# Batch 0's last attention rows go straight to the joint rows; turns, output projection and additions one unit earlier

**Trace summary.** The page is one execution under the profiler, slowest core; times in us unless marked ns, Lnnn a source line. Parts: engine busy times, 40 slices in busy tenths (PEclk is TensorE's granted clock), DMA queues, the critical chain, the costliest instruction groups (busy, mean ns, idle before and its releaser), DMA issues.

```text
span 561.1 us, 10165 instructions
## 1 busy us (share of the span) xinstructions
PE 504.4 (90%) x2770; PEld 310.0 (55%) x2770; DVE 378.4 (67%) x1083; ACT 305.8 (55%) x755; POOL 251.6 (45%) x428
## 2 busy tenths in 40 slices
PE   1999789999989999999979889999888889999990
PEld 1546345544544554544534544454343778999990
DVE  6351677778758878878847786887773566555652
ACT  2723143855844854854843584475585645666650
POOL 7334045336325436436415423635652036776541
PEclk9975575999989999999989999999999889999996
DMA  5059934733842763743750742375527001334113
GB/s 176 19 111 311 297 106 96 188 96 88 190 106 52 170 162 69 180 89 83 171 133 9 176 109 58 72 160 170 203 49 196 8 20 49 106 111 123 49 53 126
DMA packets 43462, 66.52 MB, mean 119 GB/s; under 512 B 14928, under 2 KB 27472, under 8 KB 43184
## 3 DMA queue, kind: packets, MB, share of 16 engines
q1 hardware_dynamic: 40400, 60.59, 42.1%
q0 software_dynamic: 2496, 5.15, 2.8%
q10 hardware_dynamic: 512, 0.13, 0.1%
HBM read 26.10 MB, written 16.99 MB: 77 GB/s over the span
## 4 chain that ended last, share of the span: by engine, by line
PE 69%; DVE 11%; DMA 6%; issue 5%; SPq 4%; ACT 3%; POOL 1%; ACTq 0%; DVEq 0%; POOLq 0%
PE bank L1452 14%; PE bank L1487 12%; PE bank L1473 11%; PE bank L1380 6%; PE bank L1688 5%; DVE m L1059 3%; DVE bank L1064 3%; PE bank L1680 3%; SPq L473 2%; PE bank L1384 2%; DMA stack<-mrow 2%; PE bank L1667 2%; DMA stack<-content 1%; PE bank L1673 1%; PE bank L1670 1%
## 5 line engine op out<-in xcount | busy, mean ns | idle before, releaser
L829 ACT ACTIVATE probs<-bank 128x512 f32<-128x512 f32 (+3 forms) x384 | 172.1, 492 | 136.2 <-PE bank L1473 134.2
L1452 PE MATMUL bank<-stack 120*128 120x512 f32 (+2 forms) x384 | 152.9, 409 | 11.5 <-DVE m L1064 5.5
L1473 PE MATMUL bank<-stack 121*128 121x512 f32 (+2 forms) x384 | 152.5, 427 | 5.5 <-DMA stack<-mrow 2.8
L696 POOL TENSOR_SCALAR_AFFINE_SELECT probs<-probs 128x128 f32<-128x128 f32 x256 | 73.2, 297 | 141.0 <-ACT probs L829 138.6
L1452 PEld LDWEIGHTS bank<-stack 120*128 120x128 f32 x384 | 75.4, 198 | 93.1 <-DVE m L1064 39.9
L1473 PEld LDWEIGHTS bank<-stack 121*128 121x128 f32 x384 | 72.0, 195 | 53.4 <-ACT probs L829 33.1
L1059 DVE TENSOR_REDUCE m<-bank 128x1 f32<-128x512 f32 x128 | 88.2, 689 | 18.6 <-PE bank L1452 17.9
L1064 DVE CUSTOM_DVE_ANT_0 bank<-bank,mask,m 128x128 f32<-128x128 f32 (+3 forms) x128 | 71.2, 556 | 19.8 <-PE bank L1452 10.4
L1064 DVE CUSTOM_DVE_ANT_0 bank<-bank,mask 128x128 f32<-128x128 f32 (+3 forms) x128 | 62.4, 505 | 29.4 <-PE bank L1452 28.3
L1487 PE MATMUL bank<-probs,vals 128*9 128x512 f32 (+3 forms) x768 | 80.0, 489 | 0.0
L1305 DVE TENSOR_TENSOR hid<-bank,sg 128x352 f32<-128x352 f32 x46 | 24.1, 524 | 33.0 <-ACT sg L950 30.5
(11 more groups left out here) (173 smaller groups left out, 714.0 us busy)
## 6 DMA issues: line engine op xcount, KB each, us to landing
stack<-rot_kh SPq DMA_DIRECT2D x64, 128.0 KB, 2.4
stack<-rot_qh SPq DMA_DIRECT2D x64, 128.0 KB, 2.4
stack<-content SPq DMA_DIRECT2D x16, 384.0 KB
stack<-rot_kl SPq DMA_DIRECT2D x32, 128.0 KB, 2.4
content<-probs SPq DMA_DIRECT2D x8, 512.0 KB, 5.3
stack<-rot_ql SPq DMA_DIRECT2D x32, 128.0 KB, 2.5
gu_in<-gate_up SPq DMA_DIRECT2D x8, 352.0 KB, 6.9
slot_x<-empty SPq DMA_DIRECT2D x4, 520.0 KB, 5.0
```

Source lines behind the costliest of these rows:

```text
L696: pool.affine_select(out=tri_p, in_=tri_p, compare_op=ALU.is_ge, fill=0.0, base=0, pattern=[[1, P]], channel_multiplier=-1).then_inc(maske ...
L829: act.activation(probs[c][:, j, p_off(c, kt):p_off(c, kt) + width], ST[n % len(ST)][:, at:at + width], ACT.Exp, scale=SCALE).then_inc(exp_ ...
L1452: pe.matmul(MX[n % len(MX)][:, 0:width], qs[p][0:QK, j, q0:q0 + P], ks[p][0:QK, j, k0:k0 + width], start=True, stop=True).then_inc(mx_done, 1)
L1473: pe.matmul(ST[n % len(ST)][:, 0:width], ks[p][0:QK + 1, j, P * kt:P * kt + P], qs[p][0:QK + 1, j, q0:q0 + width], start=True, stop=True). ...
```

**Old kernel.**

| what | value |
|---|---|
| time, median of 3 (lowest to highest) | 558.4 us (558.3 to 564.37) |
| profiled execution: its own time / span of its trace | 562.89 / 561.1 us |
| mean granted TensorE clock | 0.93 |
| TensorE matmuls, busy | 504.4 us (90%) |
| VectorE, busy | 378.4 us (67%) |
| ScalarE, busy | 305.8 us (55%) |
| chain that ended last: TensorE / VectorE / DMA / "issue" | 69% / 11% / 6% / 5% |

**Reference program.**

```python
# x: 2 batches x 1024 tokens x 128 features; 16 heads, content width 8, rotary width 32
def block(x):
    h = layernorm(x)
    q, k, v = latent_projections(h)             # content from rank 32/64, rotary part rotated
    s = einsum('bhqd,bhkd->bhqk', q, k) / sqrt(40)
    out = einsum('bhqk,bhkd->bhqd', softmax(causal(s)), v)   # joined to (b, t, 16 * 8)
    x = x + out @ W_o
    h2 = layernorm(x)
    p = softmax(h2 @ router.T)                  # 8 experts, the top 2
    return x + sum_over_top2(p_e * down_e(silu(gate_e(h2)) * up_e(h2)))   # inner width 352
```

**Patch.** The normalised rows of unit 3 are written by VectorE into `at_n` in SBUF and no longer through DRAM; the other three groups of batch 0 are loaded into `at_n` in items 0 and 1 of unit 4, and x in item 4. The turns are issued in items 4 and 5 of unit 4, W_o and the additions in its items 6 and 7, the two roots (with a table load on ScalarE) in item 0 of unit 5, and the turns of the normalised rows in item 6 of unit 5. The counts that the waits compare with follow.

```diff
--- before.py
+++ after.py
@@ -514,7 +514,7 @@
                     for h in range(2):
 
 
-                        if (u, s) == (G + 1, 5):
+                        if (u, s) == (G + 1, 1):
 
                             sp.wait_ge(y1_ok, h + 1)
                             sp.dma_start(y1_d[:, KT * h:KT * h + KT, :], x1[0][:, KT * h:KT * h + KT, :]).then_inc(y1_st[h], 16)
@@ -522,7 +522,7 @@
                         if 0 <= n < 2 * HG and not last:
                             wait(sp, st_done, PER_UNIT * u + before(s // HG, s % HG) + h * WORK[s // HG] // 2)
                             load_rotary(u + 1, n % HG, n // HG)
-                    if s in (5, 7) and u > 0:
+                    if s in (5, 7) and u % G > 0:
                         store_att(u - 1, (s - 5) // 2)
 
                     if 1 <= u < G and s < 2:
@@ -539,13 +539,13 @@
                         sp.dma_start(tab[:, :], slot_tab).then_inc(ld_tab2, 16)
                         sp.dma_start(wo[:, :], w_o).then_inc(ld_wo, 16)
                         sp.dma_start(rw[:, :], router).then_inc(ld_wo, 16)
-                    if u == G and s in (6, 7):
-
-                        c = s - 6
-                        sp.wait_ge(att_st[c], 16 * G)
-                        sp.dma_start(at_n[:, KT * c:KT * c + KT, :], attn[:, KT * c:KT * c + KT, :])\
-                          .then_inc(ld_at[c], 16)
-                    if (u, s) == (G + 1, 0):
+                    if u == G and s < NC:
+
+                        sp.wait_ge(wk_full, 8 * G)
+                        sp.wait_ge(att_st[s], 16 * (G - 1))
+                        sp.dma_start(at_n[:, KT * s:KT * s + KT, 0:(G - 1) * HG * DH],
+                                     attn[:, KT * s:KT * s + KT, 0:(G - 1) * HG * DH]).then_inc(ld_at[s], 16)
+                    if (u, s) == (G, 4):
 
                         sp.wait_ge(pv_done, QUADS * G)
                         sp.dma_start(x1[0], x[:, 0:TB, :]).then_inc(ld_x1[0], 16)
@@ -564,7 +564,7 @@
 
                         c = (s - 5) // 2
                         sp.wait_ge(logit_ok, 1)
-                        sp.wait_ge(att_st[c], 16 * u)
+                        sp.wait_ge(att_st[c], 16 * (u - 1))
                         sp.dma_start(at_n[:, KT * c:KT * c + KT, 0:(G - 1) * HG * DH],
                                      attn[:, TB + KT * c:TB + KT * c + KT, 0:(G - 1) * HG * DH])\
                           .then_inc(ld_at[NC + c], 16)
@@ -910,16 +910,16 @@
                         if i is not None and not last:
                             high(u + 1, i)
 
-                        if (u, s, k) == (G, 7, 3):
+                        if (u, s, k) == (G, 5, 0):
                             turned_att(0)
-                        if (u, s, k) == (G + 1, 0, 0):
+                        if (u, s, k) == (G, 6, 0):
                             turned_att(1)
-                        if (u, s, k) == (G + 1, 5, 4):
+                        if (u, s, k) == (G + 1, 0, 5):
                             root(0)
                             root(1)
+                        if (u, s, k) == (G + 1, 6, 3):
+                            turned_x(0)
                         if (u, s, k) == (G + 1, 7, 1):
-                            turned_x(0)
-                        if (u, s, k) == (G + 1, 7, 4):
                             turned_x(1)
                         if (u, s, k) == (FREE, 0, 4):
                             exps(0)
@@ -1072,8 +1072,8 @@
                 wait(dve, att_ok, n)
                 dve.reciprocal(rec[:, :, :], o[:, :, :, DH]).then_inc(rec_ok, 1)
                 dve.wait_ge(rec_ok, n + 1)
-                if v < UNITS - 1:
-                    wait(dve, att_st[c], 16 * v)
+                if v % G < G - 1:
+                    wait(dve, att_st[c], 16 * (v - v // G))
                     dst = att[:, c, :, :]
                 else:
                     dst = at_n[:, KT * c:KT * c + KT, (G - 1) * HG * DH:G * HG * DH]
@@ -1259,9 +1259,9 @@
 
             first = mix(0)
 
-            BEATS = {(G + 1, 4, 1): 1, (G + 1, 4, 2): 1, (G + 1, 4, 4): 1, (G + 1, 4, 5): 1, (G + 1, 5, 0): 1,
-                     (G + 1, 5, 1): 1, (G + 1, 5, 5): 1, (G + 1, 6, 0): 1, (G + 1, 6, 2): 1, (G + 1, 6, 4): 2,
-                     (G + 1, 7, 0): 1,
+            BEATS = {(G, 6, 2): 1, (G, 6, 3): 1, (G, 6, 4): 1, (G, 7, 0): 1, (G, 7, 1): 1, (G, 7, 2): 1,
+                     (G + 1, 5, 0): 1, (G + 1, 5, 1): 1, (G + 1, 5, 4): 1, (G + 1, 5, 5): 1, (G + 1, 6, 0): 1,
+                     (G + 1, 6, 2): 1,
                      (G + 2, 0, 2): 2, (G + 2, 0, 5): 1, (G + 2, 4, 5): 2, (G + 2, 5, 0): 2, (G + 2, 5, 1): 2,
                      (G + 2, 5, 2): 2, (G + 2, 5, 4): 2, (G + 2, 5, 5): 2, (G + 2, 6, 0): 2, (G + 2, 6, 3): 2,
                      (G + 2, 7, 0): 2, (G + 2, 7, 1): 2, (G + 2, 7, 2): 2, (G + 2, 7, 3): 2, (G + 2, 7, 4): 2,
@@ -1499,7 +1499,7 @@
             def turn_att(i):
 
                 pe.wait_ge(ld_at[i], 16)
-                pe.wait_ge(att_ok, NC * (i // NC + 1) * G - (1 if i == 2 else 0))
+                pe.wait_ge(att_ok, NC * (i // NC + 1) * G - (1 - i % NC))
                 for t in range(KT):
                     tr = pe.transpose(WK[:, P * t:P * t + P], at_n[:, KT * (i % NC) + t, :], ident[:, :])
                 tr.then_inc(at_turned, 1)
@@ -1580,7 +1580,7 @@
                                 pe.wait_ge(ld_wr, 32 * (u + 2))
                                 wait(pe, att_ok, 2 * (u - 1))
                                 if u == G + 1:
-                                    pe.wait_ge(attT_ok, 2)
+                                    pe.wait_ge(y1_ok, 2)
                                 if u == FREE:
                                     pe.wait_ge(x2T_ok, 2)
                             if q == 4:
@@ -1589,21 +1589,20 @@
                                 pe.wait_ge(route, 2)
                             pe.wait_ge(wk_free, 8 * (u + 1) + q)
                             project(u + 1, q, WK)
-                        if (u, s, k) == (G, 7, 2):
+                        if (u, s, k) == (G, 4, 5):
                             turn_att(0)
-                        if (u, s, k) == (G, 7, 5):
-                            pe.wait_ge(attT_ok, 1)
+                        if (u, s, k) == (G, 5, 5):
                             turn_att(1)
-                        if (u, s, k) == (G + 1, 4, 0):
-                            pe.wait_ge(wk_free, 8 * (u + 2))
+                        if (u, s, k) == (G, 6, 1):
+                            pe.wait_ge(attT_ok, 2)
                             attended(0)
-                        if (u, s, k) == (G + 1, 4, 4):
-                            pe.wait_ge(att_ok, 2 * u - 1)
+                        if (u, s, k) == (G, 6, 5):
+                            pe.wait_ge(y1_ok, 1)
                             attended(1)
-                        if (u, s, k) == (G + 1, 6, 5):
+                        if (u, s, k) == (G + 1, 6, 1):
                             pe.wait_ge(att_ok, 2 * u)
                             turn_x(0)
-                        if (u, s, k) == (G + 1, 7, 2):
+                        if (u, s, k) == (G + 1, 6, 5):
                             pe.wait_ge(x2T_ok, 1)
                             turn_x(1)
                         if (u, s, k) == (FREE, 0, 2):
@@ -1617,8 +1616,8 @@
                         if k == 2 and s in (4, 5) and u > 0:
                             pe.wait_ge(wk_free, 8 * min(u + 2, UNITS))
                             wait(pe, att_ok, 2 * (u - 1) + s - 4)
-                            if u == G + 1:
-                                pe.wait_ge(y1_ok, s - 3)
+                            if (u, s) == (G, 5):
+                                pe.wait_ge(attT_ok, 1)
                             if last:
                                 pe.wait_ge(route, 24)
                             turn_sums(u - 1, s - 4)
```

**Predicted.** TensorE was taken as the bound; savings of 0.7 us in unit 4 and 7.5 in unit 5 made 8.2 us, from 558.4 to 550.2 us, expected between 547.0 and 554.5.

**Effect.** Change in run time: -1.3%.

The changed kernel takes 553.36 us (median of 6, 550.29 to 555.06), the kernel before 560.49 us in the same comparison (556.75 to 564.37). The ratio is 0.9871 with a 95% interval of 0.983 to 0.9911: about 7.2 us faster (5.0 to 9.5 by the interval), clear of noise, and within 2%. Ratios and their intervals use only the fast runs, those within 1.5% of the fastest run of their kernel, while a median given beside one is of all its runs.

The account below looks back on a forecast made before the run.

Parts of the forecast that it names:

- The round trip through DRAM: Unit 4: no more wait for its rows' store and load; the load alone holds the chain for 3.01 us.
- The roots: Unit 5: table load of 1.28 us ahead of 8 exponentials per item moves to first item, mostly hidden by three score banks.
- Unit 4: Keeps about 3.4 us of TensorE work and 0.5 of waits: 3.9 against 4.6, saving 0.7 us.
- Unit 5: Keeps about 1.3 us for turns of x and 1.0 of waits: 2.3 against 9.8, saving 7.5 us.
- The other side: Unit 4's last items stall TensorE by 5 us and more, root's loads still hold unit 5: 559 to 562 us; slower 0.03.
- the 11.2 us for over 2%: Units 4 and 5: needs 11.2 of 14.4 us excess, of which 4.7 is TensorE work that stays; chance 0.1.

Follow-up runs that it names:

- the second trace of the kernel before: The kernel before, profiled once more with no edit; 560.36 us, ratio 0.9982 to runs of the same kernel beside it.
- a second comparison of the two kernels: The changed kernel run once more with no edit against the kernel before; 550.53 us, ratio 0.9797.
- the trace with the late roots: Changed kernel with roots put back into item 5 of unit 5, normalisation and turns of x at their old places; 556.34 us, ratio 0.9935.
- the four kernels in between: Kernel before plus direct rows, then early turns, then W_o and additions in unit 4, then early roots; 555.22, 557.88, 556.34, 551.18 us.

**Why the prediction was right, and which terms were off.**

The forecast was 550.2 us from 558.4, a ratio of 0.985; measured were 553.36 us from 560.49, a ratio of 0.9871, that is 7.2 us instead of 8.2. Of the 3.2 us between 550.2 and 553.36, 2.1 are the start, which later runs of the kernel before put higher, and 1.1 the smaller saving.

**Main cause.** TensorE bounds the attention units, and its idle time in units 4 and 5 (the first two units of batch 1's attention, in which the side work of batch 0 is done) fell: from 3.56 + 4.90 = 8.46 us in the second trace of the kernel before (45.67 and 49.39 us long, busy 42.11 and 44.49) to 2.06 + 0.60 = 2.66 us in the changed one (45.62 and 42.63 us long, busy 43.56 and 42.03). That is 5.8 of the 6.8 us by which the two units became shorter (95.06 to 88.25). The other 1.0 us is recorded busy time for the same matmuls; a part of it is that matmuls behind a wait are recorded longer (the same eight of W_o with 1.16 us behind a wait and 1.05 without). The 6.8 us lie within the interval of the whole kernel's 7.2 (5.0 to 9.5); a second comparison of the two kernels gave 11.4 us with an interval down to 6.7. The traces show nothing beyond the 6.8: the rest of the span was 464.5 and 460.9 us in two traces of the kernel before, 462.4 and 462.0 in two of the changed one. No single part carries it. Added one after the other to the kernel before, they shortened the two units thus: rows written directly in SBUF 2.1 us; turns early 0.7 at best (0.3 longer as measured, with a chance wait of 1.0 in it); W_o and the additions in unit 4 1.3; the roots in item 0, with the normalisation earlier too, 1.8, or 2.8 with a fall of the clock that the trace with the late roots held; the turns of x earlier 1.0. Each step was read from one trace.

**The round trip through DRAM.** The prediction said that TensorE stood still for part of the store and load of the joint rows. With that removed alone, unit 4 fell from 45.67 to 43.56 us: the two waits, 0.7 and 1.5 us, went, one of 0.2 us for a copy came, and the whole kernel's ratio was 0.9964 (0.9918 to 1.0009). Right, but it is under a third of the gain.

**The roots.** The prediction said that two table loads (1.28 us each) in an item with 8 exponentials hold the scores, and that three score banks hide most of it in the first item. Right. In item 5 TensorE waited 1.3 us for exponentials in the kernel before and 1.8 us with the roots put back into the changed kernel; in item 0 the projections stayed 2.96 to 3.06 us apart while ScalarE spent 3.1 us on loads and roots. That the three banks are what hides it was not tested apart from the place. The Trainium skill, ScalarE: Activation LUTs, section "What ACT_TABLE_LOAD costs", gives about 1.28 us for the load, which agrees, and adds a drain of about 1.38 us to every switch. This trace shows no such gap: load, two roots and load together took 3.09 us, from 288.62 to 291.71 us. The measurement decides.

**Unit 4 (forecast: 0.7 us shorter; measured: 0.1).** The term that was mis-sized is the waits that remain. The prediction gave 0.5 us for ScalarE's copies; the trace has 1.2 for them (0.8 of W_o for the copy of the turned rows, 0.4 of the turned sums for a copy) and 0.6 of the row-maxima chunks for VectorE, which the forecast put at nothing: 1.8 together. The turned sums wait because they share one bank with the turned rows, and W_o because it needs the copied rows; both stand close, as the two sets of turned sums are only 4.95 us apart in a plain unit (unit 3, which has none of this work). The work itself was over-priced, 3.4 us where TensorE's busy time is 43.56 against 40.70 us in the plain unit, 2.9. Work and waits make the 4.6 us by which the unit still exceeds the 41.01 us of the plain one; 3.9 were forecast.

**Unit 5 (forecast: 7.5 us shorter; measured: 8.2 on the first traces, 6.8 against the second trace of the kernel before).** The excess over a plain unit that the prediction shared out, 9.8 us, held 1.5 us that do not come in every execution: TensorE's granted clock stood at 0.50 from 288 to 291 us in the trace that it was read from, and at 1.00 in the second with the same waits (50.85 against 49.39 us). The prediction took that as something to be saved. On the other side it left unit 5 2.3 us over a plain unit, and 1.6 us were left: the work was 1.3 us as forecast, but the waits came to 0.3 us and not to 1.0. The second error takes back 0.7 us of the first one's 1.5. That the forecast of 8.2 us for both units stands so near the 8.4 of the first two traces is luck: with the clock at 1.00 in both it is 6.8.

**The other side did not come.** The prediction's way to a slower kernel was a stall of TensorE by 5 us and more in unit 4, with VectorE and ScalarE nearly full and one bank for all. VectorE was busy 36.21 of 45.62 us there and delayed TensorE by 0.6 us, ScalarE's copies by 1.2. The bounds of 547.0 to 554.5 us held, and the 11.2 us for over 2% were not there by the first comparison and by the traces: 6.8 of the 95.06 us went. The second comparison, 0.9797 with 0.9712 to 0.9881, does not decide about 2%.

**Left open.** The first trace of the changed kernel spends 2.1 us more than that of before from the second projection of unit 6 to the end (218.98 against 216.84 us). In the second traces it is 0.7 us (217.95 against 217.25), and the four kernels in between, whose edits lie in units 4 and 5 too, took 215.68 to 218.32 us there, so a cost of the change is not shown. Open too is whether the waits of the kernel before make a fall of the clock likelier.

**What to carry to other kernels.**

Price side work in a pipelined stage by the wait that it causes at its place, not by its own time: the same 3.1 us of table loads and roots cost 1.3 to 1.8 us of TensorE in a stretch where ScalarE was busy for 9.1 of 10 us with them, and nothing visible in one where it had room. Moving work within the bounding engine gains nothing by itself, and only the waits around it can be saved: here W_o's move made one unit 1.75 us longer and the next 3.0 us shorter, and the difference is in the waits. Before an excess of a stage is shared out among causes, look at the granted clock in narrow windows and at a second trace; 1.5 us of 9.8 were a fall of the clock that the second trace, with the same code and the same waits, did not have.

**What the hardware showed beside that.**

TensorE's clock fell from its higher level (granted 1.00) to half of it (0.50) within attention, in the falls looked at each time behind a stretch in which it idled, and cost 1.0 to 1.5 us; but the same idleness did not always bring it. Busy time before and through the fall, first trace of the kernel before:

```profile
284.00:286.00 2.00, 0.65 (x10) 0.35 (x2) 1.05 (x6) 1.77 (x6) 0.97 (x4) 1.00 0.97 228
286.00:288.00 2.00, 1.09 (x7) 0.77 (x7) 0.49 (x2) 1.04 (x2) 0.29 (x1) 1.00 0.94 251
288.00:289.00 1.00, 0.70 (x1) 0.50 (x2) 0.00 (x0) 0.05 (x1) 0.00 (x0) 0.51 0.78 148
289.00:290.00 1.00, 1.00 (x3) 0.34 (x1) 0.00 (x0) 0.00 (x0) 0.00 (x0) 0.50 0.80 152
```

Two 128x512 matmuls of a projection that take 1.02 to 1.10 us elsewhere took 2.04 us there. The Trainium skill, TensorE: Matmul & The Clock Gate, section "What's actually happening", has these two levels, 1.2 and 2.4 GHz, with the lower one after idleness; the falls seen here agree.

The executions of one kernel differed by more than this change brings, and the traces show a part of it: waits of the chain for the small transfer of the row maxima. One of 4.5 to 4.9 us at 66 to 67 us is in every trace; the others come in some. Ahead of unit 4 they are these in the second trace of the kernel before (start, us, what):

```profile
106.74 2.23 DMA stack<-mrow
...
150.85 3.35 DMA stack<-mrow
...
189.22 2.31 DMA stack<-mrow
...
192.37 4.55 DMA stack<-mrow
```

In the second trace of the changed kernel there is one, with 2.22 us at 232.03 us. The code up to there is the same. Where such a transfer comes late, a 41.0 us unit becomes up to 2.8 us longer (unit 1 of the first trace of the kernel before, 43.84 us from projection to projection: TensorE idled for 1.9 us for this transfer, and behind it the granted clock was 0.61 from 158.0 to 159.4 us and 0.50 from there to 161.3).
